# The last store of the last tile of a pairwise bilinear product, split by columns and rows

## The edit

The store of the 120 pairs of the last tile becomes 29 stores. The 65 pairs of the fields 8 to 12 go as 128 rows. The 45 pairs of the fields 14 to 22 go in 12 stores: for each remainder b from 0 to 3 of the row number by four, the rows b, b+4, b+8, ... in runs of 21, 7 and 4. The 10 pairs of field 13 follow in 16 stores of 8 rows, again four apart. Every store still has a semaphore count of 16. All other tiles and stores stay as they are.

```diff
--- before.py
+++ after.py
@@ -87,6 +87,26 @@
 
     CHUNKS = [(0, 8), (8, F - 1)]
     FIRST_CHUNKS = [[(0, 2), (2, 4), (4, 6), (6, 8)], [(8, 10), (10, 14), (14, F - 1)]]
+
+
+
+    APART = 4
+
+    def rows_apart(first, n):
+        return slice(first, first + APART * (n - 1) + 1, APART)
+
+    BY_SEVEN = [rows_apart(b + APART * j, n) for b in range(APART) for j, n in ((0, 21), (21, 7), (28, 4))]
+    BY_EIGHT = [rows_apart(b + APART * j, 8) for b in range(APART) for j in range(0, P // APART, 8)]
+    LAST_PARTS = [((8, 13), [slice(0, P)]), ((14, F - 1), BY_SEVEN), ((13, 14), BY_EIGHT)]
+
+    def parts_of(tile, c):
+
+        if tile == 0:
+            return [(fields, slice(0, P)) for fields in FIRST_CHUNKS[c]]
+        if tile == TILES - 1 and c == len(CHUNKS) - 1:
+            return [(fields, rows) for fields, groups in LAST_PARTS for rows in groups]
+        return [(CHUNKS[c], slice(0, P))]
+
 
     W_CUTS = [0, BANK, W_FIRST[11], W_FIRST[1], W_FIRST[8], W_FIRST[2], W_FIRST[3], W_FIRST[4], W_FIRST[5], W_COLS]
     X0_FIELDS = 4 * T_COUPLES
@@ -138,7 +158,7 @@
         def stored_before(t, c):
 
 
-            return 16 * sum(len(FIRST_CHUNKS[c]) if k == 0 else 1 for k in range(t % OUT_BUFFERS, t, OUT_BUFFERS))
+            return 16 * sum(len(parts_of(k, c)) for k in range(t % OUT_BUFFERS, t, OUT_BUFFERS))
 
         @block.sync
         def _(sp):
@@ -152,15 +172,15 @@
                 sp.dma_start(x_sb[t][:], x_tiles[t]).then_inc(x_loaded[t], 16)
 
             def store(tile, buf, loads, first, left):
-                for n, fields in enumerate(CHUNKS):
-                    for i0, i1 in FIRST_CHUNKS[n] if first else [fields]:
+                for n in range(len(CHUNKS)):
+                    for (i0, i1), rows in parts_of(tile, n):
                         last = max(u for u, (m, _) in enumerate(vector_units) if 2 * m < i1)
                         sp.wait_ge(scaled, tile * SCALED + scaled_to(last))
                         if i1 > POOL_FIELD:
                             sp.wait_ge(pooled, (tile + 1) * POOLED)
                         cols = pair_cols(i0, i1)
-                        sp.dma_start(out_tiles[tile, :, cols],
-                                     out_sb[tile % OUT_BUFFERS][:, cols]).then_inc(stored[tile % OUT_BUFFERS][n], 16)
+                        sp.dma_start(out_tiles[tile, rows, cols],
+                                     out_sb[tile % OUT_BUFFERS][rows, cols]).then_inc(stored[tile % OUT_BUFFERS][n], 16)
 
             all_tiles(store)
             for t in range(TILES, TILES + OUT_BUFFERS):
```

## What the kernel has to compute

```python
# x: (4096, 24, 64), W: (276, 64, 64), float32
xi = x[:, i_idx, :]
xj = x[:, j_idx, :]
return jnp.einsum('bpe,pef->bpf', xi, W) * xj     # (4096, 276, 64)
```

## The kernel as it stood

| | |
|---|---|
| median of 3 runs | 767.68 us (767.67 to 767.73) |
| profiled execution, its own time | 768.05 us |
| its span | 766.3 us |
| PE, DVE, POOL, ACT busy | 631.1, 581.2, 253.1, 174.1 us |
| DMA over the span | 319.89 MB in 16029 packets, mean 417 GB/s |
| HBM written, read | 289.41 MB, 29.88 MB |
| share of the chain that ended last | DMA out_dram<-out_sb 51%, PE 36%, DVE 8% |

### Its profile

The page is one execution under the profiler, slowest core; times in us unless marked ns, Lnnn a source line. Parts: engine busy times, 40 slices in busy tenths (PEclk is TensorE's granted clock), DMA queues, the critical chain, the costliest instruction groups (busy, mean ns, idle before and its releaser), DMA issues.

```text
span 766.3 us, 9187 instructions
## 1 busy us (share of the span) xinstructions
PE 631.1 (82%) x3392; PEld 398.2 (52%) x3392; DVE 581.2 (76%) x1152; ACT 174.1 (23%) x481; POOL 253.1 (33%) x358
## 2 busy tenths in 40 slices
PE   7999879978898878799788986879978889888850
PEld 4555546545565445465455654546545556555530
DVE  4999877967787858879677886868867788778750
ACT  2222222212222212222122221212212222222210
POOL 1444433323332324323233332333413333233430
PEclk9999998999999989989899998999999999989985
DMA  9999999999999999999999999999999999999994
GB/s 351 425 429 427 443 417 435 427 429 441 426 419 437 425 429 435 425 424 434 431 420 442 428 428 401 420 432 416 416 435 416 426 421 425 414 414 421 423 397 195
DMA packets 16029, 319.89 MB, mean 417 GB/s; under 512 B 1776, under 2 KB 1776, under 8 KB 7280
## 3 DMA queue, kind: packets, MB, share of 16 engines
q1 hardware_dynamic: 11664, 296.10, 90.6%
q10 hardware_dynamic: 4320, 23.20, 7.3%
HBM read 29.88 MB, written 289.41 MB: 417 GB/s over the span
## 4 chain that ended last, share of the span: by engine, by line
DMA 51%; PE 36%; DVE 8%; ACT 0%; issue 0%; POOL 0%; DVEq 0%; POOLq 0%; ACTq 0%
DMA out_dram<-out_sb 51%; PE unit L246 33%; DVE out_sb L320 8%; PE unit L235 4%; DMA x_sb<-x_dram 1%; ACT out_sb L202 0%; POOL out_sb L226 0%; DVEq L316 0%; POOLq L100 0%; ACTq L198 0%
## 5 line engine op out<-in xcount | busy, mean ns | idle before, releaser
L320 DVE TENSOR_TENSOR out_sb<-unit,x_sb 128x448 f32<-128x448 f32 (+3 forms) x1152 | 581.2, 578 | 158.1 <-PE unit L246 157.7
L246 PE MATMUL unit<-w_sb,xt_sb 64*128 64x448 f32 (+7 forms) x3008 | 573.4, 518 | 100.7 <-ACT out_sb L202 100.4
L246 PEld LDWEIGHTS unit<-w_sb,xt_sb 64*128 64x128 f32 x3008 | 357.5, 199 | 260.9 <-ACT out_sb L202 115.8
L226 POOL TENSOR_TENSOR out_sb<-out_sb,x_sb 128x256 f32<-128x256 f32 (+6 forms) x352 | 252.4, 740 | 488.2 <-ACT out_sb L202 488.2
L202 ACT COPY out_sb<-unit 128x256 f32<-128x256 f32 (+6 forms) x352 | 114.2, 384 | 443.3 <-PE unit L246 254.1
L178 ACT COPY xt_sb<-unit 128x384 f32<-128x384 f32 x128 | 61.4, 480 | 121.4 <-PE unit L235 121.4
L235 PEld LDWEIGHTS unit<-identity,x_sb 128*128 128x128 f32 x384 | 40.7, 143 | 79.5 <-DVE out_sb L320 66.3
L235 PE MATMUL unit<-identity,x_sb 128*128 128x128 f32 x384 | 70.9, 296 | 7.2 <-DMA x_sb<-x_dram 5.7
L178 ACT ACT_TABLE_LOAD x1 | 1.3, 1283 | 1.2 <-PEq L341 1.2
L213 POOL TENSOR_SCALAR_AFFINE_SELECT identity<-identity 128x128 f32<-128x128 f32 x1 | 0.3, 292 | 0.2 <-POOL identity L211 0.2
L211 POOL MEMSET identity<- 128x128 f32 x1 | 0.2, 204 | 0.3 <-POOLq L341 0.3
## 6 DMA issues: line engine op xcount, KB each, us to landing
out_dram<-out_sb SPq DMA_DIRECT2D x31, 4992.0 KB, 26.9
out_dram<-out_sb SPq DMA_DIRECT2D x31, 3840.0 KB, 27.3
x_sb<-x_dram ACTq DMA_DIRECT2D x29, 768.0 KB, 17.7
out_dram<-out_sb SPq DMA_DIRECT2D x2, 1440.0 KB, 11.7
x_sb<-x_dram SPq DMA_DIRECT2D x2, 768.0 KB, 11.7
out_dram<-out_sb SPq DMA_DIRECT2D x1, 1472.0 KB, 12.8
out_dram<-out_sb SPq DMA_DIRECT2D x1, 1312.0 KB, 10.0
out_dram<-out_sb SPq DMA_DIRECT2D x1, 1184.0 KB, 10.0
```

Of the source, the lines that this page charges most:

```text
L226: nc.gpsimd.tensor_tensor(here, here, x_sb[buf][:, xj:xj + jn * E], ALU.mult).then_inc(pooled, 1)
L246: done = nc.tensor.matmul(unit_ps[s][:, h, 0:jn * E], xt_sb[buf][rows, m, :], w_sb[rows, col:col + jn * E], start=True, stop=True)
L320: nc.vector.tensor_tensor(out_sb[tile % OUT_BUFFERS][:, o:o + jn * E], unit_ps[s][:, h, 0:jn * E], x_sb[buf][:, xj:xj + jn * E], ALU.mult) ...
```

## Forecast, written ahead of the run

The prediction took the kernel as bound by its output stores and its end by one DMA engine. A gain of 4.3 us, less some 0.5 us for small packets, gave 763.9 us, range 761.8 to 767.4 us.

## On the chip

Run time went up by 1.4%.

| | before | after |
|---|---|---|
| median | 767.7 us (767.67 to 767.87, 4 runs) | 778.03 us (777.59 to 779.39, 4 runs) |
| profiled execution, its own time | 768.05 us | 779.39 us |
| its span | 766.3 us | 777.6 us |

The ratio is 1.0135, with a 95% interval of 1.0123 to 1.0147: the change makes the kernel slower by 10.3 us, where 3.8 us faster had been forecast.

A forecast was written before the change was run, and what follows sets the result against it.

The forecast's parts named there:

- the end hangs on one late engine: At the kernel's end, from 755 us: about one DMA engine works on alone, traffic falling from 413 to 31 GB/s.
- the relief: Last tile's store: the 55 cut-out pairs leave the late engine altogether, 8 x 14080 B less, 4.3 us saved.
- The number of engines for a store: Cut stores: each runs on the largest number of engines up to 16 that divides its rows, the lowest-numbered ones.
- The issue price: Issuing the small stores: 0.56 us each, so 28 more from 742.1 us are out by 757.8 us, ahead of the data.
- the others have room: Other engines at the end: about 9 us of room; the fullest takes 6.0 us more, to about 761 us.
- The rival for slower: Last tile: 28 small stores cost their engines 0.4 us more each, 11 us on the fullest; about 775 us; chance of slower 0.11.

## Afterwards

### Why the prediction was wrong: the late engine got more rows, not fewer

**The main cause.** The kernel's end is set by one DMA engine, the late engine, that runs about 9 us behind the other 15. The change did not relieve it but doubled its share of the 55 pairs cut out: 16 rows of 45 pairs and 16 of 10 pairs in place of 8 and 8. Before, this engine wrote eight rows of 30720 B from 756.24 to 765.32 us. After, its last data ended at 775.37 us, 10.05 us later, of a span longer by 11.3 us. Its larger share makes 4.5 us of that by size, and 5.4 us are rows of it that were stretched while stores on few engines were in flight. With the same 55 pairs stored as one store of 119 rows and one of 9, three stores in place of 29 in all, it had 18 rows of them in place of 8, and the kernel took 774.59 us where the kernel before took 767.92 us. So the uneven load makes 6.7 us without the many issues, 5.3 us of it by the size of the late engine's rows and 1.2 us by stretched ones.

**The sum, term by term**, for the profiled execution, whose 779.39 us are 1.4 us above the median:

- 4.5 us are data. At 0.621, 0.433 and 0.104 us for a row of 16640, 11520 and 2560 B, the late engine's last share is 8 x 0.621 + 16 x 0.433 + 16 x 0.104 = 13.6 us in place of 9.1 us.
- 5.4 us are rows of the late engine that took longer than others of their size: 39936 B in 3.84 us in place of 1.48, 16640 B in 2.40 us in place of 0.62, 11520 B in 1.47 us in place of 0.43, and two by 0.12 us. They come while stores on fewer than 16 engines run beside it. With the small stores cut to one pair each (256 B a row, the rest left out) no row of it was long, so the count of small stores alone does not do it. With the 45 pairs back in one store of 128 rows none was long either; with the 10 pairs back in one store instead, its rows still lost 4.5 us. So the stretching came with the stores of the 45 pairs. With adjacent rows in place of rows four apart 3.3 us were left. What stretches them was not shown.
- 1.3 us are semaphore writes. The late engine's 16 stores of 10 pairs end back to back, their data 0.104 us apart and their semaphore landings 0.188 us, so that the last lands 1.73 us behind the data where it was 0.46 us before.

Together 11.2 us of the 11.3 us.

**That the end hangs on one late engine** was right. Traffic fell from 413 to 31 GB/s at 755 us, and every run that gave this engine more rows was slower (768.04 us became 776.64, 770.85 and 776.94 us, and 767.92 us became 774.59 us).

**The step that failed** was the relief. It was put as between 4.3 us (the 55 pairs leave the late engine altogether) and nothing (they are dealt evenly), and the forecast took the 4.3 us. The runs showed 4.5 us more data on it in place of 4.3 us less. The third case, that the late engine is one of those that get more, was left out, though nothing in the trace told which engine it was. The prediction worked out 404480 B for the fullest engine, as 20 rows of 45 pairs and 16 of 10, but gave the late engine none of it. The number of engines for a store was as the Trainium skill says (DMA: Bandwidth & Descriptors, "Why a DMA increments its semaphore by 16 and not by 1"): 200 semaphore writes were added, 4 x (7 + 7 + 4) + 16 x 8. What the same section says of which engines, the lowest-numbered, was cited, and the question whether the late one is among them was not asked. The traces do not number the engines, so no run here shows which ones a store took. The late engine had 16 rows of the 45 pairs, 3 + 1 from each group of stores of 21, 7 and 4 rows, and not the fifth that a share in the stores of 4 rows gives. So it is one of the seven but not one of the four, as if every store of a shape ran on the same engines. With the 55 pairs as 68 and 60 rows it had 4 rows in place of 8 and was done 1.9 us earlier.

**The issue price was too low.** The prediction took 0.56 us from loads of 128 rows and had 28 stores out by 757.8 us; they went out by 773.7 us, at 1.2 to 1.3 us each while the engines were busy, up to 3.7 us, and 0.67 us at the end. With one pair in each small store it was 0.625 us once the long rows were through on most engines, and the issues ended at 765.7 us. That kernel took 769.14 us where the kernel before took 768.04 us. So 763.9 us was out of reach with 28 small issues even if the late engine had got nothing. But the issues did not set the end of the slow result: with the 10 pairs back in one store they ended at 762.3 us, and the kernel still took 776.64 us. In the slow result itself the last issue was out at 773.7 us, 1.6 us before the late engine came to its row of that store.

**That the others have room** was half right. An engine ready at 755 us can carry more until 764 us, but with the 55 pairs stored as 68 and 60 rows the four engines that carried the 68 rows took to 764.9 to 766.4 us in place of 764 us, as stretched rows held each of them up by 1.4 us or more. What the late engine gained there was lost on them: 768.87 us beside 767.92 us, no clear difference.

**The rival for slower**, each small store costing its engines 0.4 us more, named 775 us, near the result by its size but with another mechanism. With the small stores cut to one pair each no row of the late engine was longer by such a cost, and it ended its rows of 16640 B at 761.05 us. The one cost of its kind that the runs show, on the late engine's 16 stores of 10 pairs, is 0.188 us for a semaphore write less 0.104 us for the data beside it: 0.084 us for each store.

**Open** is why this engine is late at all, and what stretches rows of it and of others. One long row and one long issue fall together: the row of 39936 B ran from 754.83 to 758.67 us and the issue of 3.73 us from 755.38 to 759.11 us. Which held the other up, if either did, no run here shows.

### What to carry to other kernels

Where one DMA engine ends last, a cut by rows helps only if it is known whether that engine is among those that the cut store runs on: count its packets of each size in a trace, or try one store whose row count leaves it out. A store whose rows do not divide over 16 engines loads the few it runs on: 119 rows ran on 7, and cost 6.7 us. Before a store is cut into many, take the price of one issue from a store of that shape with the queues full, here 1.2 us, and not the 0.56 us of a load or the 0.33 us of a store of 128 rows.

### What the runs showed of the hardware that was not expected

- With rows four apart, an issue of a store on 4, 7 or 8 engines took SyncE 1.2 to 1.4 us while all engines had long rows in their queues (up to 751 us), and 0.62 us once most of them had few left. With 8 adjacent rows it took 0.29 us at the end. A store of 128 rows took 0.33 us with the queues full, and 0.47 us where it came last, behind the stores of the 45 pairs.
- Semaphore writes of one engine, for stores that end back to back, landed 0.188 us apart.
- With stores on fewer than 16 engines in flight, single packets took 1.3 to 4.7 times as long as others of their size (11520 B in up to 2.01 us in place of 0.43, 39936 B in 3.84 us in place of 1.48), on the late engine and on others. In the kernel before, one of the last 241 rows did (39936 B in 2.08 us).
